# Attention steps of a cross-attention and mixture-of-experts layer: two blocks moved in TensorE's queue

### Which function is being tuned?

```python
def attention(x, ctx):                      # x is layer-normed, 4 batches of 256 tokens, 16 heads of 8
    q, k, v = heads(x @ Wq + bq), heads(x @ Wk + bk), heads(x @ Wv + bv)
    att = where(causal, einsum("bhqd,bhkd->bhqk", q, k) * scale, -inf)
    y = einsum("bhqk,bhkd->bhqd", softmax(att), v)
    qc, kc, vc = heads(x @ Wcq + bcq), heads(ctx @ Wck + bck), heads(ctx @ Wcv + bcv)   # 64 context keys
    y = y + einsum("bhqk,bhkd->bhqd", softmax(einsum("bhqd,bhkd->bhqk", qc, kc) * scale), vc)
    return merge_heads(y) @ Wp + bp

def ffn(x):                                 # x is layer-normed, 1024 tokens routed over 32 experts, top 8
    w = normalised_top8(sigmoid(x @ Wr + br))
    shared = (silu(x @ Wg_s + bg_s) * (x @ Wu_s + bu_s)) @ Wd_s + bd_s
    routed = sum_e w[:, e] * ((silu(x @ Wg[e] + bg[e]) * (x @ Wu[e] + bu[e])) @ Wd[e] + bd[e])
    return shared + routed

x = x + attention(layernorm(x), ctx)
x = x + ffn(layernorm(x))                   # out: 4 x 256 x 128, float32
```

### What was edited?

For steps with i + 2 < 16 the change makes two moves in TensorE's queue; no engine gets other work, and the waits are those that the moved blocks bring with them. `turn_out(i - 2)` goes from behind `scores(i, 2)` into `natural(i + 2)`, between the cross scores and tile 1. `attend_self(i - 1)` goes from ahead of the tails of the step to behind them, so that both parts of attend follow the tails. Steps 14 and 15 keep their order.

```diff
--- before.py
+++ after.py
@@ -1363,7 +1363,7 @@
                                     stop=True)
                 ins.then_inc(m_cv, 1)
 
-            def natural(i):
+            def natural(i, output=-1):
 
                 b, g = divmod(i, GROUPS)
                 KR = SHIFT_ROW
@@ -1406,6 +1406,8 @@
                                     query_rows[0:KR, b % 2, g, 1, P * t:P * (t + 1)],
                                     ckey_blocks[0:KR, g, b, :, :], start=True, stop=True)
                 ins.then_inc(m_nat, 1)
+                if output >= 0:
+                    turn_out(output)
                 if i:
                     tile_1()
 
@@ -1543,13 +1545,9 @@
                 if i + 1 < STEPS:
                     turn_max(i + 1)
                 if i + 2 < STEPS:
-                    natural(i + 2)
+                    natural(i + 2, i - 2)
                     scores(i, 2)
-                    if i >= 2:
-                        turn_out(i - 2)
                     scores(i, 3)
-                    if i:
-                        attend_self(i - 1)
                 else:
 
                     attend_self(i - 1)
@@ -1558,6 +1556,8 @@
                     scores(i, 3)
                 for name, b in tail_at.get(i, ()):
                     tail(name, b)
+                if i and i + 2 < STEPS:
+                    attend_self(i - 1)
                 if i:
                     attend_context(i - 1)
                 for name, b in late_at.get(i, ()):
```

### Where does the old version spend its time?

The page is one execution under the profiler, slowest core; times in us unless marked ns, Lnnn a source line. Parts: engine busy times, 40 slices in busy tenths (PEclk is TensorE's granted clock), DMA queues, the critical chain, the costliest instruction groups (busy, mean ns, idle before and its releaser), DMA issues.

```text
span 211.1 us, 4012 instructions
## 1 busy us (share of the span) xinstructions
PE 193.0 (91%) x1239; PEld 139.6 (66%) x1251; DVE 163.8 (78%) x377; ACT 140.7 (67%) x275; POOL 95.5 (45%) x149
## 2 busy tenths in 40 slices
PE   7967988998999999898998886999999999999993
PEld 2635755766766767665765654778888888887662
DVE  2889994667688987987666799675788878887882
ACT  3457776778789888787786754754676566555571
POOL 7799881242182657448455053244255332220020
PEclk9999999999999999999999999699999999999997
DMA  4365423222342234101111100000033000000003
GB/s 117 86 150 138 111 71 75 43 70 75 89 94 68 71 83 114 39 0 40 40 38 37 37 0 2 3 0 0 2 75 79 17 2 0 0 3 0 0 0 99
DMA packets 20433, 10.39 MB, mean 49 GB/s; under 512 B 11881, under 2 KB 18542, under 8 KB 20414
## 3 DMA queue, kind: packets, MB, share of 16 engines
q1 hardware_dynamic: 19290, 9.24, 17.7%
q0 software_dynamic: 672, 0.69, 1.3%
q10 hardware_dynamic: 452, 0.23, 0.5%
HBM read 4.51 MB, written 0.52 MB: 24 GB/s over the span
## 4 chain that ended last, share of the span: by engine, by line
PE 65%; DVE 12%; issue 8%; ACT 8%; POOL 4%; DMA 1%; POOLq 1%; DVEq 0%; ACTq 0%
PE psum L1282 12%; PE psum L1283 11%; PE psum L1284 11%; PE psum L1385 5%; PE psum L1613 3%; PE psum L1458 3%; PE psum L1470 3%; PE psum L1480 3%; PE psum L1440 2%; PE psum L1435 2%; PE psum L1384 2%; PE psum L1421 2%; PE psum L1405 2%; PE psum L1444 1%; PE psum L1463 1%
## 5 line engine op out<-in xcount | busy, mean ns | idle before, releaser
L869 ACT ACTIVATE gate<-psum,bias_cols 128x512 f32<-128x512 f32 (+2 forms) x35 | 23.5, 674 | 31.8 <-PE psum L1284 31.7
L756 ACT ACTIVATE probs<-psum 128x512 f32<-128x512 f32 x64 | 36.9, 598 | 2.8 <-PE psum L1440 1.4
L1225 DVE SCALAR_TENSOR_TENSOR gated<-psum,bias_cols,gate 128x512 f32<-128x512 f32 x32 | 24.0, 749 | 11.4 <-ACT gate L869 10.9
L607 POOL TENSOR_TENSOR w_ffn_lo<-w_ffn,w_ffn_hi 128x384 fp32r<-128x384 f32 x17 | 20.7, 1216 | 25.8 <-ACT w_ffn_hi L770 25.8
L1282 PE MATMUL psum<-xT_hi,w_ffn_hi 128*128 128x512 f32 x66 | 27.1, 410 | 0.0
L1283 PE MATMUL psum<-xT_lo,w_ffn_hi 128*128 128x512 f32 x66 | 26.5, 401 | 0.0
L1284 PE MATMUL psum<-xT_hi,w_ffn_lo 128*128 128x512 f32 x66 | 26.0, 394 | 0.0
L1385 PE MATMUL psum<-key_blocks,query_rows 96*128 96x512 f32 x48 | 23.0, 522 | 0.3 <-issue 0.3
L1238 DVE TENSOR_TENSOR hid<-gated,psum 128x512 f32<-128x512 f32 x32 | 21.8, 683 | 1.6 <-PE psum L1613 0.6
L665 POOL TENSOR_TENSOR hid_lo<-hid,hid_hi 128x512 fp32r<-128x512 f32 x9 | 11.6, 1293 | 24.5 <-ACT hid_hi L876 24.5
L631 POOL TENSOR_SCALAR_AFFINE_SELECT probs<-probs 128x512 f32<-128x512 f32 x16 | 10.2, 640 | 27.1 <-ACT probs L756 27.0
(11 more groups left out here) (179 smaller groups left out, 475.6 us busy)
## 6 DMA issues: line engine op xcount, KB each, us to landing
query_rows<-queries SPq DMA_DIRECT2D x46, 64.0 KB, 2.0
key_rows<-keys SPq DMA_DIRECT2D x39, 32.0 KB, 1.9
w_ffn<-in_L_ffn_Wg SPq DMA_DIRECT2D x16, 64.0 KB, 1.9
w_ffn<-in_L_ffn_Wu SPq DMA_DIRECT2D x16, 64.0 KB, 2.1
w_ffn<-in_L_ffn_Wd SPq DMA_DIRECT2D x16, 64.0 KB, 2.1
ckey_rows<-ckeys POOLq DMA_DIRECT2D x12, 32.0 KB, 1.9
key_rows<-keys POOLq DMA_DIRECT2D x9, 32.0 KB, 1.9
x_sb<-in_x SPq DMA_DIRECT2D x2, 128.0 KB, 2.7
```

The costliest lines, as they stand in the source:

```text
L607: ins = pool.tensor_tensor(w_ffn_lo[:, k, :, :], w_ffn[:, k, :, :], w_ffn_hi[:, k, :, :].bitcast(F32), ALU.subtract).then_inc(ffn_lo, 1)
L756: act.activation(probs[:, i % 2, c, :], bank(B_ST + c % 2), ACT.Exp, scale=SCALE).then_inc(exp_done, 1)
L869: act.activation(gate[rows_of(n), n % 3, part], psum[of, B_GATE + n % 2, part], ACT.Silu, bias=bias_cols[of, BIAS_GATE + u:BIAS_GATE + u + ...
L1225: dve.scalar_tensor_tensor(out=gated[:, n % 3, :], in0=bank(B_UP + n % 2), scalar=bias_cols[:, BIAS_UP + u:BIAS_UP + u + 1], in1=gate[:, n ...
```

### How long did it take before?

| | before |
|---|---|
| measured, median of 3 | 213.03 us (212.35 to 213.05) |
| profiled execution, its time | 212.95 us |
| profiled execution, its span | 211.1 us |
| TensorE matmul (PE) busy | 193.0 us, 91% |
| VectorE (DVE) busy | 163.8 us, 78% |
| ScalarE (ACT) busy | 140.7 us, 67% |
| GpSimd (POOL) busy | 95.5 us, 45% |
| granted TensorE clock, mean | 0.986 |

### Faster or slower?

Slower: a run takes 0.78% more time than it did.

| | before | after |
|---|---|---|
| measured beside each other, median of 4 each | 213.04 us (212.35 to 213.09) | 214.55 us (214.17 to 214.89) |
| ratio | | 1.0078, 95% interval 1.0048 to 1.0108 |
| profiled execution, time / span | 212.95 / 211.1 us | 214.17 / 212.4 us |
| granted TensorE clock, mean | 0.986 | 0.999 |

The account below looks back on a forecast made before the run. TensorE was taken to set the pace of the attention steps, waiting for VectorE in step 10. Terms 2.2 + 1.9 - 1.4 = +2.7 us gave 215.8 us, from 212.3 to 218.3.

Parts of the forecast that it names:

- The turn waits for the shift copy: Steps 2 to 9 and 13: the moved turn of outputs waits for ScalarE's copy, 0.2 to 0.3 us each, about 2.2 us.
- attend_self behind VectorE in steps 10 to 12: Steps 10 to 12: VectorE is late by itself, so attend_self's 0.8 us become path; less some slack, 1.9 us.
- Steps 6 to 9 have `o_norm` in time: Steps 6 to 9: the earlier turn of outputs makes o_norm early enough for the products ahead of attend_self; no size given.
- The gain in steps 1 to 5: Steps 1 to 5: projections come 0.8 us sooner before the next max turn, so its waits mostly go, about 1.4 us.
- The other side: Every step: VectorE's chain shortens, slack absorbs the shift wait, the 1.4 us gain stays; 211.3 us, chance of faster 0.16.

### Why was the prediction right, and which of its terms were off?

The prediction said 215.8 us, 212.3 to 218.3, most likely slower; measured were 214.55 us against 213.04 us, a ratio of 1.0078 (1.0048 to 1.0108).

**The main cause, shown.** From step 5 on the new order makes TensorE stand behind two other engines. The turn of outputs wants the shared PSUM bank while ScalarE's copy of the shift (the turned row maxima) still reads it: 11 waits, 3.1 us, where before there was one of 0.3 us. In steps 10 and 12 a tail, a batch's other work, waits 0.61 and 1.12 us for `o_norm`, VectorE's normalised outputs, and `attend_self`, the products of the self-attention's probabilities with the values, now stands behind that wait and not inside it. Against this stand 1.76 us won in steps 1 to 5, where the tails of steps 1 to 4 are input projections. With both moves made in steps 1 to 4 alone the kernel took 210.84 us, 0.9897 of before; with them in all steps the steps from 5 on are 2.07 + 1.20 + 0.28 = 3.55 us longer than in that kernel, and 3.55 - 1.76 = 1.79 us is what the trace shows between before and after.

**The turn waits for the shift copy: right, and near in size partly by luck.** The prediction read from one step of the timeline that the cross products end some 0.3 us ahead of the copy's end, and took 0.2 to 0.3 us in nine steps, 2.2 us. Of the ten new waits nine were 0.23 to 0.27 us and one 0.41 us. But with the turn of outputs alone moved, each of steps 6 to 9 and 11 grew by 0.47 to 0.49 us. In step 7 the turn starts 0.42 us later than the matmul in its place did before, and tile 1 behind it loses another 0.09 us. With both moves made, steps 6, 7, 9 and 11 grew by only 0.26 to 0.34 us: `attend_self` behind the tails saves about 0.2 us in a step without a wait for VectorE (step 11 took 6.03 us with it there and 6.25 us with it ahead of the tails; step 1 took 6.98 us, 7.17 before). The prediction had neither the larger price nor that saving, and they nearly cancel. With the turn one place later, behind tile 1, and `attend_self` ahead of the tails in steps 10 to 12, the waits were gone, and steps 2 to 9 and 13 were 1.6 us shorter than in the changed kernel.

**attend_self behind VectorE in steps 10 to 12: right in two of the three steps, and taken too large.** The prediction priced it at 1.9 us, three steps of 0.8 less some slack; the steps are 1.22 us longer, and with `attend_self` ahead of the tails there again they were 1.06 us shorter. Two things were off. First, step 11 isn't one of them: no wait of its tail's matmuls is listed, and its 0.26 us are the turn's wait for the shift. Steps 10 and 12 grew by 0.33 and 0.63 us, 0.96 together. Second, VectorE's lateness was taken from the trace of before as it stood. In step 10 `o_norm` began at 85.34 us before and at 85.19 after, though TensorE had begun that step 0.29 us later. VectorE's two key block products, which stand ahead of `o_norm` in its queue, had been held up before, and weren't after. First the rows of before, then those of after:

```profile
82.89 1.05 DVE L936 TENSOR_SCALAR key_blocks<-key_rows,head_mask 100x256 fp32r<-100x256 f32 x2
...
83.16 0.64 POOL L631 TENSOR_SCALAR_AFFINE_SELECT probs<-probs 128x512 f32<-128x512 f32 x1
```

```profile
83.18 0.61 DVE L936 TENSOR_SCALAR key_blocks<-key_rows,head_mask 100x256 fp32r<-100x256 f32 x2
...
83.45 0.83 POOL L631 TENSOR_SCALAR_AFFINE_SELECT probs<-probs 128x512 f32<-128x512 f32 x1 [0.16 <-ACT probs L756]
```

Before, VectorE's pair took 1.05 us and GpSimd's select 0.64; after, the pair took 0.61 us and the select 0.83. The second of the pair (0.73 us long before, 0.35 after) and the select began within 0.05 us of each other both times: before at 83.21 and 83.16, after at 83.44 and 83.45. The Trainium skill, in "SBUF — State Buffer", section "Who interferes with whom", says that a `tensor_scalar` in a 2-port mode and a GpSimd instruction lock each other out of a shared port pair, and that whichever issues first keeps it. These two traces agree, as one of the two is held up each time; that the order decides isn't borne out by every trace, for with the turn of outputs behind tile 1 the select is recorded 0.01 us behind VectorE's second instruction, and VectorE still took 1.05 us:

```profile
81.78 1.05 DVE L936 TENSOR_SCALAR key_blocks<-key_rows,head_mask 100x256 fp32r<-100x256 f32 x2
...
82.05 0.64 POOL L631 TENSOR_SCALAR_AFFINE_SELECT probs<-probs 128x512 f32<-128x512 f32 x1
```

What the 0.44 us are worth can be read from step 10 of the kernels. `o_norm` begins 4.81 us into the step where the pair took 1.05 us (before, and with the turn behind tile 1) and 4.37 us into it where it took 0.61. `attend_self` behind the wait costs 85.90 to 86.67, 0.77 us, and 0.77 - 0.44 is the 0.33 us by which the step grew; with the turn behind tile 1 and the pair at 1.05 us again, the step was 0.44 us longer than in the changed kernel. In step 12 VectorE's `x_norm` pair ahead of `o_norm` took 1.77 us before and 1.60 after, where in step 8 it took 0.60 and 0.76. In step 12 GpSimd had work of its own beside it, selects and a subtraction of 1.00 us for the feed-forward weights, but no kernel was run without that work, and that it is what makes VectorE late there isn't shown.

**Steps 6 to 9 have `o_norm` in time: wrong for step 8.** The prediction took no loss there beyond the shift wait. Step 8 grew from 5.10 to 5.75 us, twice as much as its neighbours, and with the shift wait taken away it was still 5.82 us. In that step VectorE normalises a batch (`x_norm`, 0.76 us) ahead of `o_norm`, so the tail waits for `o_norm`, 0.63 us with the turn behind tile 1. It is the same mechanism as in steps 10 and 12, and the prediction missed one step of it, worth some 0.35 us.

**The gain in steps 1 to 5: right in kind, too small.** The prediction gave 1.4 us, for the waits of the max turn for VectorE's readers, of which it took most to go. With both moves in steps 1 to 4 alone the gain was 1.76 us, and that is after the shift waits of steps 3 and 4; with the turn behind tile 1 it was 1.84 us at the start of step 5, and step 5 itself 0.33 us shorter, about 2.2 us. All of those waits went, and they are 0.8 + 0.6 + 0.4 = 1.8 us in the trace of before. Step 1, which had none of them and in which only `attend_self` moves, was 0.19 us shorter. VectorE's own waits of 0.43 us for the turn ended too, but whether that added to the gain isn't shown.

**The other side.** The prediction's strongest case for a faster kernel was that the shift wait would vanish in slack and VectorE's shorter chain would pay in every step. VectorE's waits for the turn did go (from 3.8 us in 9 times to 0.3 in one, between 29 and 110 us), but TensorE sets the pace of steps 5 to 9, and there VectorE only waited longer for the next scores (from 4.7 to 10.5 us). The sum, +2.7 us, was above the 1.8 us of the traces, because two terms erred to the same side: the loss in steps 10 to 12 was 0.96 us in place of 1.9, and the gain 1.76 in place of 1.4. Step 8's 0.35 us was missing on the other side, and what is left for the shift waits is 3.55 - 0.96 - 0.35 = 2.24 us, the 2.2 us of the prediction, though over seven steps from step 5 on and not nine; those of steps 3 and 4 are already taken off the 1.76.

### What carries over to other kernels?

Blocks of an in-order queue that share a buffer should be moved with the reader's end time beside them: one block too early (the turn ahead of tile 1) it waited 0.23 to 0.41 us in ten steps, and one place later no such wait was left. Move a block ahead of its old neighbours only in the steps where the trace shows a wait that it ends: here in 4 of 13 steps, which alone made the kernel 1% faster, while the same order everywhere made it 0.8% slower. And judge a mended wait by stretches of the trace, not by the total: with the turn behind tile 1 the kernel gained 1.49 us in one stretch and lost 1.65 us in the next, until `attend_self` was put back ahead of the tails in steps 10 to 12.

### What did the runs show of the hardware?

The granted clock can fall after a short wait in a stream that is otherwise dense: in the kernel with the turn of outputs behind tile 1 it was 0.60 over the 2.7 us behind a wait of 1.47 us, and eight matmuls took 0.94 us in place of 0.62, while waits of 1.5 and 2.0 us in the traced execution with `attend_self` alone moved left it at 1.00. The same program can get either: of the four executions of that last kernel two had a mean clock of 1.00 and took 216.6 us, and two had 0.98 and took 218.7 us; where it fell in those two no trace shows.

The same two instructions of VectorE took 1.05 us where GpSimd's select beside them took 0.64, and 0.61 us where the select took 0.83, with starts that differ by a few hundredths of a microsecond. And a matmul group that waits for its bank costs more than the idle time listed for it: the wait of 0.27 us in step 7, with the turn of outputs alone moved, put the next group's start 0.42 us later.
